# First loads, bank zeroing and the order of a few VectorE steps at the head of an eight-core chain of four image blocks

## The chip, the cores and the metric

The kernel runs on one Trainium2 chip, on 8 cores, one image of the batch on each. A core has five engines with instruction streams of their own: TensorE (PE) for matmuls, VectorE (DVE), ScalarE (ACT), GpSimd (POOL) and SyncE (SP). They wait for one another through semaphores. SP, ACT and POOL also issue DMAs, each on its own queue. The metric is the time of the slowest core in microseconds of the device; a profiled execution adds a span for each core, from its first instruction to its last.

## The reference, cut to what matters

Four blocks follow each other on an image of 128 channels and 32 x 32 places. The change touches only the first, a linear attention with two convolutions behind it. With n = 1024 places:

```python
Q, K, V = (1x1 convolutions of x by qw, kw, vw, with biases)
Qn, Kn = Q, K over their norms
agg_dom = einsum('bnk,bk->bn', Qt, Kn.sum(-1))
denom = 1.0 / (n + agg_dom + EPS)
vsum = V.sum(-1)
kv = einsum('bkn,bcn->bkc', Kn, V)
qkv = einsum('bnk,bkc->bcn', Qt, kv)
wv = (vsum[:, :, None] + qkv) * denom[:, None, :]
attn = einsum('oc,bchw->bohw', rw, wv) + rb
h = conv3x3(attn, c1w) + c1b
h = conv3x3(h, c2w) + c2b
return h * x + x
```

Behind it come a position attention with dilated depthwise convolutions, a state-space scan over rows and columns of a reduced image, and a deformable convolution, whose samples are gathered from a table in HBM by 72 indirect DMAs.

## The kernel before

The instructions of each engine are written out by hand, in one block for each engine, with a semaphore for each kind of result. An engine runs its list in order; a wait holds all that is behind it on the same engine. Many factors are kept as a rounded high part and a low part (`fp32r`), so that a product is three fast matmuls: high by high, high by low, low by high. The function `product` issues these.

The first stage goes as follows. ACT issues two loads of the first weights into the tile `wa`: columns 0 to 4C (keys' and queries' weights, `vw`, `rwT`), semaphore `wa_in`, and the rest (the biases `qb`, `rb`, `vb`, the identity and the keys' bias), semaphore `wb_in`. SP issues the image in two halves (`x_in`, `x_in1`), then the first convolution's weights into `cstage[0]` (`c1_in`); it then waits for the second image half and issues the rest of the weights (`wt_in`) and the second convolution's weights (`c2_in`).

TensorE starts with four calls of a filler, `early` (L372), which multiplies ones into a bank that nobody reads; each call is two matmul instructions. After `wa_in` it multiplies `vw` by `rwT` (L380), so that V comes out already turned by rw, calls the filler, waits for `wb_in`, multiplies v's bias by `rwT` (L383), calls the filler, waits for the first image half's high part (`xh`), calls the filler again, and waits for the low weights (`wl`). `keys_values(t)` (L358, inside `product`) then makes keys and values of tile t, 128 places, after the image's low part (`xl`). ACT makes the high parts of weights and image (L767, L769, L771, L775), VectorE the low ones (L916); VectorE adds the biases (L929) and ACT squares the keys and takes roots of their sums (L784, L800).

Next to come on TensorE are `query_norms` (L403), a column sum of squared queries; four matmuls of zeros into banks 0 to 3 (L421); `value_sums` (L411, L412), the sum of values over all places from VectorE's sum of the image, `xsum`; the key-value product over the eight tiles (L425); `vsums` (L431), which adds the value sums times the query norms to the output tiles in banks 0 to 3; the second half's `query_norms`; and `mixed_rows` (L437), which adds queries times the key-value product. Two tiles share a bank. As the banks were zeroed, all matmuls of `vsums` and `mixed_rows` add.

VectorE in that stretch makes `xsum` (L951), the low part of the first half's queries (L933, `query_low(0)`), then for each half of the tiles the reciprocal of the keys' norms (L956) and the scaling of the values by it (L937, `over_norm`; one instruction for the first four tiles, two for the others). Between the halves it copies the value sums out of their bank (L962, `rrow`), for which it waits for `rvr_ps`. ACT copies the key-value product (L806), then the first convolution's weights (L808, after `c1_in`), then takes a root of the second half's query norms (L788), for which `vsums(1)` waits. ACT's copy of the second convolution's weights is L816. Far behind are the gathers (L348), issued by POOL.

Of the kernel before, what the change touches and what calls it, by code (L numbers as in the profile page):

```python
# [13 lines left out]
CORES, C, H, W = 8, 128, 32, 32  # L14
# [19 lines left out]
ROUND = float(3 * 2 ** 22)  # L34


FIRST = [("kq", 2 * C), ("vw", C), ("rwT", C), ("qb", 1), ("rb", 1), ("vb", 1), ("ident", C), ("kb", C)]
REST = [("pwT", 3 * R), ("pwS", 3 * 96), ("dww", 27), ("dwb", 3), ("pwb", 3), ("sel", 96),
        ("coT", C), ("den", 1), ("winY", INNER), ("winG", C), ("dwr", TAPS * INNER), ("wd", C), ("wv", C), ("wout", C),
        ("w1", C), ("woff", 4 * 32), ("w2K", TAPS * CB), ("w3T", C), ("base", T * 18), ("sum4", CB),  # L40
# [16 lines left out]
def build(nc, x, first, rest, convs, table, out):  # L57
    with ExitStack() as ctx:
# [17 lines left out]
        def bank(i, n=1):  # L76
            return psum[:, i * HALF:(i + n) * HALF]
# [137 lines left out]
        def half_of(ap, h):  # L215
            return ap[:, h * HALF:(h + 1) * HALF]
# [39 lines left out]
        @block.sync  # L256
        def _(sp):
            sp.dma_start(half_of(xin, 0), half_of(x, 0)).then_inc(S["x_in"], 16)
            sp.dma_start(half_of(xin, 1), half_of(x, 1)).then_inc(S["x_in1"], 16)
            sp.dma_start(cstage[0], convs[:, 0:9 * C]).then_inc(S["c1_in"], 16)  # L260
            sp.wait_ge(S["x_in1"], 16)
            sp.dma_start(wt[:], rest).then_inc(S["wt_in"], 16)
            sp.dma_start(cstage[1], convs[:, 9 * C:18 * C]).then_inc(S["c2_in"], 16)

            tiles = table.rearrange("(t p) c -> p t c", p=QP)
            for n, (a, b) in enumerate(PIECES):
                if n == 1:
                    sp.wait_ge(S["quads_v"], 1)
                else:
                    sp.wait_ge(S["quads_a"], n // 2 + 1)  # L270
                sp.dma_start(tiles[:, a:b, :], quads[:, a:b, :]).then_inc(S["table_in"], 16)
            sp.wait_ge(S["ob"], 4)
            sp.dma_start(half_of(out, 0), half_of(res, 0)).then_inc(S["stored"], 16)
            sp.wait_ge(S["stored"], 16 * 2)
# [77 lines left out]
        def _(pe):  # L352
# [16 lines left out]
            def early(n=1):  # L369

                for _ in range(n):
                    mm(bank(3)[:, 0:256], ones[:], ones[:].unsqueeze(1).to_broadcast([128, 2, 128]), start=True, stop=True)  # L372

            def tile_of(t):
                return bank(t // 2)[:, 256 * (t % 2):256 * (t % 2) + C + 2]
# [2 lines left out]
            early(4)  # L378
            pe.wait_ge(S["wa_in"], 16)
            mm(bank(6)[:, 0:C], w("vw"), w("rwT"), start=True, stop=True).then_inc(S["wv_ps"], 1)  # L380
            early()
            pe.wait_ge(S["wb_in"], 16)
            mm(bank(7)[:, 0:C], vec("vb").to_broadcast([128, 128]), w("rwT"), start=True, stop=True).then_inc(S["vb_ps"], 1)  # L383
            early()
            pe.wait_ge(S["xh"], 1)
# [7 lines left out]
                product(bank(t % 4)[:, 0:2 * C], lambda i: xs[:, i, 128 * t:128 * (t + 1)],  # L393
                        lambda i: wkvq[:, i, 0:2 * C]).then_inc(S["kvt_ps"], 1)

            for h in range(2):
                for t in range(HT * h, HT * h + HT):
                    keys_values(t)
                product(bank(4 + h), lambda i: wkvq[:, i, 2 * C:3 * C], lambda i: half_of(xs[:, i, :], h)).then_inc(S["q_ps"], 1)

            def query_norms(b, h):
# [3 lines left out]
            def value_sums():  # L405
# [5 lines left out]
                    mm(out, xsum[:], wkvq[:, i, C:2 * C].bitcast(F32), start=i == 0, stop=False)  # L411
                mm(out, vbn[:], w("rwT"), start=False, stop=True).then_inc(S["rvr_ps"], 1)  # L412

            pe.wait_ge(S["vb_sb"], 1)
            query_norms(7, 0)
            pe.wait_ge(S["zeroed"], 8)
            pe.wait_ge(S["kvt_sb"], T)
            nothing = nm[:].rearrange("p a b -> p (a b)")[:, 0:128]
            for b in range(4):

                mm(bank(b), nothing, half_of(xs[:, 0, :], 0), start=True, stop=False)  # L421
            value_sums()
            for t in range(T):
                pe.wait_ge(S["kn"], 1 if t < HT else 2 + (t - HT) // 2)
# [3 lines left out]
            def vsums(h):  # L428
                pe.wait_ge(S["nrow"], h + 1)
                for t in range(HT * h, HT * h + HT):  # L430
                    mm(tile_of(t), nrow[0:1, 128 * t:128 * (t + 1)], rrow[:], start=False, stop=False)  # L431

            def mixed_rows(h):
                pe.wait_ge(S["ql"], h + 1)
# [323 lines left out]
        @block.scalar  # L758
        def _(act):
            a_ = nc.scalar.activation  # L760
            act.dma_start(wa[:, 0:4 * C], first[:, 0:4 * C]).then_inc(S["wa_in"], 16)
            act.dma_start(wa[:, 4 * C:FIRST_COLS], first[:, 4 * C:]).then_inc(S["wb_in"], 16)

            act.wait_ge(S["zeroed"], 1)
            a_(spare[:, 0:1], ones[:, 0:1], ACT.Sqrt)
# [145 lines left out]
        def _(dve):  # L911
# [37 lines left out]
                biased(t)  # L949
            dve.wait_ge(S["fold"], 5)  # L950
            v.tensor_reduce(xsum[:], fold[:, 0:128], AX_X, ALU.add).then_inc(S["xsum"], 1)  # L951
            query_low(0)
            for h in range(2):
                tiles = slice(HT * h, HT * h + HT)
                dve.wait_ge(S["krt"], h + 1)
                v.reciprocal(kvt[:, tiles, 2 * C:], kss[:, tiles].unsqueeze(2).to_broadcast([128, HT, 2])).then_inc(S["krn"], 1)  # L956
                dve.wait_ge(S["krn"], h + 1)
                dve.wait_ge(S["kvt_sb"], T)
                if h == 0:
                    over_norm(0, HT)  # L960
                    dve.wait_ge(S["rvr_ps"], 1)
                    v.tensor_copy(rrow[0:1, 0:C], bank(7)[32:33, 0:C]).then_inc(S["rrow"], 1)  # L962
                else:
                    over_norm(HT, HT + 2)
                    over_norm(HT + 2, T)
            dve.wait_ge(S["m2_sb"], 1)
            low(m2[:, 1, :], bank(6)[:, 0:C + 2], m2[:, 0, :]).then_inc(S["m2_sb"], 1)
            query_low(1)
# [377 lines left out]
```

## Time and profile before

| | us |
|---|---|
| median of 3 runs | 228.94 (228.55 to 229.57) |
| profiled execution, time | 227.87 |
| its spans on the 8 cores | 220.0 to 224.7 |
| slowest core in it | core 6, span 224.7 |
| outside that span (227.87 - 224.7) | 3.2 |
| busy on core 6: TensorE, weight loads, VectorE | 125.4, 77.8, 103.1 |
| busy on core 6: ScalarE, GpSimd | 49.5, 92.2 |

Spans start at a core's first instruction, and all times of rows count from there. Busy time is a sum over the whole span, in which different engines lead at different times; the last 100 us are the gathers and what follows them. The stage that the change touches is the first 25 us.

### The profile page before, as it was taken

To read this page: it belongs to the slowest core of one execution; us is meant where nothing else is said; L and a number is where in the kernel's file an instruction comes from. 1 tells how busy PE (TensorE), PEld (TensorE's weight loads), DVE (VectorE), ACT (ScalarE), POOL (GpSimd) and SP (SyncE) were. 2 spreads that over 40 slices of the span, in tenths; PEclk is the share of its full clock that TensorE was granted. 3 is DMA by queue.
4 is the path that set the end of the run, shared out by engine and by line. 5 is a ranking of instruction groups with operands and counts; after the bars stand their busy time and mean duration, and the time that the engine had idled before them with its cause. 6 is when DMAs were issued, how large, how long until landed. Compare 5 with 4: busy or idle time off the path is not lost.

```text
span 222.1 us, 1775 instructions; the slowest of 8 cores (220.0 to 224.7 us)
## 1 busy us (share of the span) xinstructions
PE 126.7 (57%) x605; PEld 78.8 (35%) x605; DVE 103.5 (47%) x236; ACT 49.5 (22%) x100; POOL 91.9 (41%) x111
## 2 busy tenths in 40 slices
PE   6799999999999999789988102020210202021140
PEld 4667877777654655347344100000000000000010
DVE  0394462412597872460665633344433344443532
ACT  2365230210758277631024000000000000000013
POOL 9910900000000000260040678777787877778700
PEclk9999999999999999999889555555555555555555
DMA  4680000000000000000003112111111111122102
GB/s 86 218 315 3 0 1 0 3 0 0 0 1 0 0 3 0 0 0 3 0 0 106 35 51 61 48 59 49 57 59 47 59 47 59 49 57 58 48 12 94
DMA packets 4809, 9.39 MB, mean 42 GB/s; under 512 B 1344, under 2 KB 2624, under 8 KB 4672
## 3 DMA queue, kind: packets, MB, share of 16 engines
q0 software_dynamic: 2304, 4.72, 7.2%
q1 hardware_dynamic: 2064, 3.90, 5.2%
q10 hardware_dynamic: 432, 0.66, 1.3%
q8 instruction: 5, 0.08, 0.1%
q14 instruction: 4, 0.03, 0.1%
HBM read 8.16 MB, written 1.11 MB: 42 GB/s over the span
## 4 chain that ended last, share of the span: by engine, by line
PE 45%; issue 19%; POOL 15%; DVE 13%; DMA 5%; ACT 2%; SPq 0%; DVEq 0%; ACTq 0%; POOLq 0%
POOL G L348 15%; PE psum L499 6%; PE psum L465 6%; PE psum L525 4%; DVE kvt L1221 4%; DMA wa<-in_first 3%; DVE G L1218 3%; PE psum L536 2%; PE psum L605 2%; PE psum L569 2%; PE psum L548 2%; PE psum L688 2%; PE psum L577 2%; PE psum L437 1%; PE psum L358 1%
## 5 line engine op out<-in xcount | busy, mean ns | idle before, releaser
L348 POOL DMA_INDIRECT G<-quad_table,ix x72 | 68.2, 947 | 25.4 <-issue 19.2
L749 PE MATMUL psum<-E,Y 128*128 128x256 f32 x16 | 9.7, 713 | 73.4 <-issue 64.7
L1218 DVE TENSOR_TENSOR G<-G,psum 128x512 f32<-128x512 f32 (+2 forms) x20 | 12.6, 632 | 48.6 <-DMA G<-quad_table,ix 48.4
L749 PEld LDWEIGHTS psum<-E,Y 128*128 128x128 f32 x16 | 4.0, 311 | 78.5 <-issue 69.1
L323 POOL TENSOR_TENSOR work<-x 128x256 f32<-128x256 f32 x2 | 1.5, 732 | 66.9 <-DVE x L1095 62.9
L903 ACT ACTIVATE kvt<-psum,bnb,bns 128x256 f32<-128x256 f32 x1 | 0.6, 564 | 91.0 <-PE psum L749 91.0
L1221 DVE TENSOR_REDUCE kvt<-G 128x128 f32<-128x512 f32 (+2 forms) x20 | 18.6, 932 | 0.7
L499 PE MATMUL psum<-attn,c 128*128 128x512 f32 x54 | 13.4, 409 | 0.4 <-ACT attn L822 0.4
L465 PE MATMUL psum<-attn,c 128*128 128x512 f32 x54 | 13.7, 410 | 0.0
L605 PE MATMUL psum<-xs,identr 128*128 128x512 f32 x37 | 13.2, 454 | 0.0
L499 PEld LDWEIGHTS psum<-attn,c 128*128 128x128 f32 x54 | 10.2, 190 | 3.3 <-issue 0.5
L465 PEld LDWEIGHTS psum<-attn,c 128*128 128x128 f32 x54 | 10.1, 190 | 2.7
L1057 DVE TENSOR_REDUCE mx<-psum 128x1 f32<-128x1024 f32 x8 | 9.2, 1216 | 1.1 <-PE psum L548 1.1
L525 PE MATMUL psum<-x1p,wf 128*96 128x512 f32 x36 | 9.1, 410 | 0.0
L339 POOL TENSOR_TENSOR res<-x 128x512 f32<-128x512 f32 x2 | 2.6, 1300 | 14.5 <-DVE x L1169 14.5
L605 PEld LDWEIGHTS psum<-xs,identr 128*128 128x128 f32 x37 | 7.4, 208 | 2.8 <-issue 1.4
L372 PE MATMUL psum<-ones 128*128 128x256 f32 x14 | 6.6, 633 | 1.0 <-POOL rrow L280 1.0
L569 PE MATMUL psum<-f 96*128 96x512 f32 x16 | 7.1, 446 | 0.0
L525 PEld LDWEIGHTS psum<-x1p,wf 128*96 128x96 f32 x36 | 5.9, 164 | 3.0
L1045 DVE COPY Y<-psum 32x512 f32<-32x512 f32 (+3 forms) x9 | 5.9, 654 | 2.2 <-PE psum L525 2.0
L308 POOL TENSOR_TENSOR c<-G,c 128x1152 fp32r<-128x1152 f32 x1 | 2.6, 2634 | 10.1 <-ACT c L808 10.1
L836 ACT ACTIVATE Y<-psum 32x512 f32<-32x512 f32 (+3 forms) x9 | 5.0, 561 | 3.0 <-PE psum L525 2.8
(239 smaller groups left out, 234.2 us busy)
## 6 DMA issues: line engine op xcount, KB each, us to landing
wt<-in_rest SPq DMA_DIRECT2D x1, 1307.5 KB, 7.3
G<-in_convs SPq DMA_DIRECT2D x2, 576.0 KB, 8.0
G<-quad_table,ix POOLq DMA_INDIRECT x72
xin<-in_x SPq DMA_DIRECT2D x2, 256.0 KB, 6.3
wa<-in_first ACTq DMA_DIRECT2D x1, 256.0 KB, 6.3
quad_table<-work SPq DMA_DIRECT2D x1, 256.0 KB, 2.4
out_x<-res SPq DMA_DIRECT2D x1, 256.0 KB
out_x<-res ACTq DMA_DIRECT2D x1, 256.0 KB
```

Source lines behind the costliest of these rows:

```text
L348: pool.indirect_dma_start(G[:, k, t, :], None, table, bass.IndirectOffsetOnAxis(ap=ix[:, TAPS * t + k:TAPS * t + k + 1], axis=0)).then_inc ...
L372: mm(bank(3)[:, 0:256], ones[:], ones[:].unsqueeze(1).to_broadcast([128, 2, 128]), start=True, stop=True)
L465: m = mm(bank(banks[h]), c1[:, i, tap * C:(tap + 1) * C], attn[:, j, dy + HR * h:dy + HR * h + HR, dx:dx + W], start=n[h] == 0, stop=n[h] ...
L499: m = mm(bank(banks[h]), cw[:, i, tap * C:(tap + 1) * C], attn[:, j, dy + HR * h:dy + HR * h + HR, dx:dx + W], start=n == 0, stop=n == 26)
L525: m = mm(bank(3 * h + n)[0:96, :], wf[:, i, dx].rearrange("p y r -> p (y r)"), x1p[:, part, image_rows(h), c0:c0 + W], start=dx == 0 and p ...
L569: mm(softmax_bank(9 * g + 1 + j), f3[:, 128 * j:128 * (j + 1)], half_of(f2, g), start=True, stop=True)\
L605: mm(bank(b), identr[:], half_of(xs[:, 0, :], 0), start=True, stop=True)
L749: mm(bank(2)[:, 0:T * CB], w2d[:, k, :], flipped[k], start=k == 0, stop=k == TAPS - 1).then_inc(S["conv_ps"], 1)
L1045: v.tensor_copy(Y[s, i, to, :], image(bank(3 * h + n)[s, :], W)[:, fr, :]).then_inc(S["Yv"], 1)
L1057: v.tensor_reduce(mx[:, t:t + 1], bank(b, 2), AX_X, ALU.max).then_inc(S["mx"], 1)
L1218: v.tensor_tensor(four, four, wq[:, a:b, k, :].unsqueeze(3).to_broadcast([128, b - a, 4, CB]), ALU.mult).then_inc(S["gw"], 1)
L1221: v.tensor_reduce(part.rearrange("p (t c) -> p t c", c=CB), four.rearrange("p t g c -> p t c g"), AX_X, ALU.add)\
```

## The change

Four edits come together. The vector `vb` moves in the first weight array ahead of `qb`, and the first of ACT's two loads takes one column more, so that it holds v's bias; TensorE then no longer waits for `wb_in` ahead of the bias product, and one call of the filler between the two products goes. SP waits for the second image half before it issues the first convolution's weights, where it waited behind them. The four zeroing matmuls go, with their waits for the zeroed tile and for all eight tiles' biases; the first matmul of `vsums` in each bank (the even tile's) carries the start flag instead. On VectorE, `query_low(0)` goes behind the first half's scaling, and the copy of the value sums goes behind both halves' scaling. The order of `keys_values` and queries on TensorE is written differently and stays the same.

```diff
-FIRST = [("kq", 2 * C), ("vw", C), ("rwT", C), ("qb", 1), ("rb", 1), ("vb", 1), ("ident", C), ("kb", C)]
+FIRST = [("kq", 2 * C), ("vw", C), ("rwT", C), ("vb", 1), ("qb", 1), ("rb", 1), ("ident", C), ("kb", C)]
...
             sp.dma_start(half_of(xin, 1), half_of(x, 1)).then_inc(S["x_in1"], 16)
+            sp.wait_ge(S["x_in1"], 16)
             sp.dma_start(cstage[0], convs[:, 0:9 * C]).then_inc(S["c1_in"], 16)
-            sp.wait_ge(S["x_in1"], 16)
             sp.dma_start(wt[:], rest).then_inc(S["wt_in"], 16)
...
             mm(bank(6)[:, 0:C], w("vw"), w("rwT"), start=True, stop=True).then_inc(S["wv_ps"], 1)
-            early()
-            pe.wait_ge(S["wb_in"], 16)
             mm(bank(7)[:, 0:C], vec("vb").to_broadcast([128, 128]), w("rwT"), start=True, stop=True).then_inc(S["vb_ps"], 1)
...
             pe.wait_ge(S["vb_sb"], 1)
             query_norms(7, 0)
-            pe.wait_ge(S["zeroed"], 8)
-            pe.wait_ge(S["kvt_sb"], T)
-            nothing = nm[:].rearrange("p a b -> p (a b)")[:, 0:128]
-            for b in range(4):
-
-                mm(bank(b), nothing, half_of(xs[:, 0, :], 0), start=True, stop=False)
             value_sums()
...
-                    mm(tile_of(t), nrow[0:1, 128 * t:128 * (t + 1)], rrow[:], start=False, stop=False)
+                    mm(tile_of(t), nrow[0:1, 128 * t:128 * (t + 1)], rrow[:], start=t % 2 == 0, stop=False)
...
-            act.dma_start(wa[:, 0:4 * C], first[:, 0:4 * C]).then_inc(S["wa_in"], 16)
-            act.dma_start(wa[:, 4 * C:FIRST_COLS], first[:, 4 * C:]).then_inc(S["wb_in"], 16)
+            act.dma_start(wa[:, 0:4 * C + 1], first[:, 0:4 * C + 1]).then_inc(S["wa_in"], 16)
+            act.dma_start(wa[:, 4 * C + 1:FIRST_COLS], first[:, 4 * C + 1:]).then_inc(S["wb_in"], 16)
...
             v.tensor_reduce(xsum[:], fold[:, 0:128], AX_X, ALU.add).then_inc(S["xsum"], 1)
-            query_low(0)
...
                 if h == 0:
                     over_norm(0, HT)
-                    dve.wait_ge(S["rvr_ps"], 1)
-                    v.tensor_copy(rrow[0:1, 0:C], bank(7)[32:33, 0:C]).then_inc(S["rrow"], 1)
+                    query_low(0)
                 else:
                     over_norm(HT, HT + 2)
                     over_norm(HT + 2, T)
+            dve.wait_ge(S["rvr_ps"], 1)
+            v.tensor_copy(rrow[0:1, 0:C], bank(7)[32:33, 0:C]).then_inc(S["rrow"], 1)
```

## Rows read from the trace of the kernel before

**Rows 1.** The list of cores: span and mean granted clock.
```profile
core 6: 224.7 us, clock 0.769
```

**Rows 2.** The chain that ended last, core 6, first 23 us: start, us, what.
```profile
1.19 7.14 DMA wa<-in_first
...
17.08 1.12 PE psum L421 x4
```

**Rows 3.** TensorE in order of time, core 6: start, duration, line, operation, tiles.
```profile
7.25 0.49 PE L380 MATMUL psum<-wa 128*128 128x128 f32 x2 [2.47 <-DMA wa<-in_first]
...
8.96 1.91 PE L372 MATMUL psum<-ones 128*128 128x256 f32 x4
10.31 2.31 PE L358 MATMUL psum<-wkvq,xs 128*128 128x256 f32 x12
```

**Rows 4.** The same stretch on core 4 (two rows), then core 0.
```profile
6.37 0.49 PE L380 MATMUL psum<-wa 128*128 128x128 f32 x2 [1.58 <-DMA wa<-in_first]
...
8.56 1.72 PE L358 MATMUL psum<-wkvq,xs 128*128 128x256 f32 x12
...
9.37 3.03 PE L358 MATMUL psum<-wkvq,xs 128*128 128x256 f32 x12
```

**Rows 5.** The key-value product on TensorE, core 6, then core 4.
```profile
18.88 2.18 PE L425 MATMUL psum<-kvt 128*128 128x130 f32 x16
...
16.81 2.18 PE L425 MATMUL psum<-kvt 128*128 128x130 f32 x16
```

**Rows 6.** The line of the gathers, core 6, then core 4: durations, first and last start.
```profile
L348 POOL DMA_INDIRECT G<-quad_table,ix x72: 943/947/1172, 123.4 to 212.4; - x72
...
L348 POOL DMA_INDIRECT G<-quad_table,ix x72: 940/944/1168, 121.2 to 210.0; - x72
```

**Rows 7.** All engines in order of time, core 6, 7 to 9.3 us.
```profile
7.95 0.62 ACT L771 ACTIVATE xs<-xin 128x512 fp32r<-128x512 f32 x1
...
8.17 0.33 SPq L262 DMA_DIRECT2D wt<-in_rest  x1
...
8.61 0.69 DVE L916 TENSOR_TENSOR xs<-xin,xs 128x512 fp32r<-128x512 f32 x1 [0.22 <-ACT xs L771]
```

**Rows 8.** Busy time by stretch, core 6; granted clock third from the end.
```profile
10.00:11.00 1.00, 1.00 (x5) 0.82 (x4) 0.00 (x0) 0.00 (x0) 1.00 (x2) 0.50 0.62 146
```

**Rows 9.** VectorE in order of time, core 6, then one row of ScalarE.
```profile
16.00 0.74 DVE L933 SCALAR_TENSOR_TENSOR q<-psum,wa,q 128x512 fp32r<-128x512 f32 x1
...
16.88 0.69 DVE L937 TENSOR_TENSOR kvt<-kvt 128x512 f32<-128x512 f32 x1
18.99 0.28 DVE L962 COPY rrow<-psum 1x128 f32<-1x128 f32 x1 [1.42 <-PE psum L412]
...
19.42 0.76 DVE L937 TENSOR_TENSOR kvt<-kvt 128x256 f32<-128x256 f32 x2
...
16.81 0.20 ACT L784 ACTIVATE kss<-kss 128x4 f32<-128x4 f32 x1
```

**Rows 10.** DMA issues, core 6: count, size of each, us from issue to landing.
```profile
G<-in_convs SPq DMA_DIRECT2D x1, 576.0 KB, 8.0
...
wt<-in_rest SPq DMA_DIRECT2D x1, 1307.5 KB, 7.6
G<-in_convs SPq DMA_DIRECT2D x1, 576.0 KB, 8.7
```

**Rows 11.** ScalarE in order of time, core 6: the convolutions' weights.
```profile
21.27 1.16 ACT L808 ACTIVATE c<-G 128x1152 fp32r<-128x1152 f32 x1
...
30.13 1.16 ACT L816 ACTIVATE c<-G 128x1152 fp32r<-128x1152 f32 x1
```

**Rows 12.** DMA: SP's queue on core 7, to 4.6 and 4.6 to 7 us; core 6, 4.6 to 7.
```profile
q1 hardware_dynamic: 225, 0.43, 52.0%
...
q1 hardware_dynamic: 171, 0.58, 70.1%
...
DMA packets 360, 0.62 MB, mean 258 GB/s; under 512 B 45, under 2 KB 129, under 8 KB 360
```

More of the change, by code:

```diff
@@ L394, in keys_values, with queries @@
                         lambda i: wkvq[:, i, 0:2 * C]).then_inc(S["kvt_ps"], 1)
-            for h in range(2):
-                for t in range(HT * h, HT * h + HT):
-                    keys_values(t)
+            def queries(h):
                 product(bank(4 + h), lambda i: wkvq[:, i, 2 * C:3 * C], lambda i: half_of(xs[:, i, :], h)).then_inc(S["q_ps"], 1)
@@ L412, in value_sums @@
                 mm(out, vbn[:], w("rwT"), start=False, stop=True).then_inc(S["rvr_ps"], 1)
+            for t in range(HT):
+                keys_values(t)
+            queries(0)
+            for t in range(HT, T):
+                keys_values(t)
+            queries(1)
             pe.wait_ge(S["vb_sb"], 1)
             query_norms(7, 0)
-            pe.wait_ge(S["zeroed"], 8)
-            pe.wait_ge(S["kvt_sb"], T)
-            nothing = nm[:].rearrange("p a b -> p (a b)")[:, 0:128]
-            for b in range(4):
-                mm(bank(b), nothing, half_of(xs[:, 0, :], 0), start=True, stop=False)
             value_sums()
```

## The prediction, made before the changed kernel ran

> **What bounds the kernel now.** I began with the list of cores: the time is that of the slowest one, core 6 with a span of 224.7 us [rows 1]. Then I followed the chain that ended last through the first 23 us of core 6. It starts with the load of the first weights' second part, which lands only at 8.33 us, goes through the product with v's bias and the filler matmuls into the first key and value products, and later through 1.12 us of zeroing matmuls [rows 2]. TensorE in order of time shows what late loads cost: core 6 begins its first products at 10.31 us, core 4 at 8.56 us [rows 3, 4]. To see whether a shift up there reaches the end I compared the same two cores further down. The key-value product starts at 18.88 us on core 6 and at 16.81 us on core 4, 2.07 us apart [rows 5]; the gathers at the end start at 123.4 and 121.2 us, 2.2 us apart [rows 6]. So a microsecond won ahead of 19 us is won at the end.
>
> **Part 1: v's bias in the first load, one filler call less.** Before, TensorE waits for the second part of the weights (8.33 us), does v's bias product, and then four filler instructions (two calls), 0.43 us apart, from 8.96 us; the first product starts behind them at 10.31 us [rows 2, 3]. Its data are ready earlier: ScalarE has rounded the first image half at 7.95 + 0.62 = 8.57 us, VectorE its low part at 8.61 + 0.69 = 9.30 us [rows 7]. After the change the bias product follows the first weight product (7.25 us) at once, and it and one filler call fit ahead of 8.57 us. The other call's two instructions stay behind the wait for that moment: 8.60 + 2 x 0.43 = 9.46 us, a little later than 9.30 us. So the first product moves from 10.31 to 9.46 us, by 0.85 us. Not all of that stays. From 10 to 11 us core 6 has half the granted clock (0.50, the 1.2 GHz level) [rows 8], and what moves into such a stretch runs slower: the twelve matmuls of the first four tiles take 3.03 us on core 0 and 1.72 us on core 4, which begins them earlier [rows 4]. If the clock comes back at the same moment as now, each microsecond of earlier start is worth 1.72 / 3.03 = 0.57 us. So this part is worth 0.85 x 0.57 = 0.48 us. The ends are 0 (where the low image half decides anyway) and 0.85 us (no slow stretch).
>
> **Part 2: no zeroing of banks.** Four matmuls over 512 columns leave the chain, with the waits ahead of them: 1.12 us [rows 2]. What is behind them, the value sums, can start at once: VectorE makes their input just ahead of the low query part, which starts at 16.00 us, and the zeroing starts only at 17.08 us [rows 2, 9]. The key-value product behind the sums would then start at about 18.88 - 1.12 = 17.76 us (times of this execution, without part 1). It needs the first four scaled tiles, which are there at 16.88 + 0.69 = 17.57 us even now [rows 9], and come sooner, because the low query part (0.74 us) goes behind them.
>
> **Part 3: the copy of the value sums and the low query part move.** VectorE now idles 1.42 us in front of that copy, until 18.99 us, and the second reciprocal and the other tiles' scaling (two instructions, 0.76 us, from 19.42 us) are queued behind it, though the root that they need is there at 16.81 + 0.20 = 17.01 us [rows 9]. In the new order I reckon from the same rows, with 0.2 us for a reciprocal (the second one fits between 18.99 + 0.28 and 19.42 us): the first from 16.0 us, scaling of four tiles to 16.9 us, the low query part to 17.6 us, the second reciprocal to 17.8 us, scaling to 18.6 us, the first of its two instructions to 18.25 us. The fifth tile is due at 17.76 us plus half of the 2.18 us that the product takes [rows 5], 18.8 us, so TensorE does not wait. The copy, 0.28 us, is done by 18.9 us, and its reader comes behind the whole product at about 19.8 us. Now the fifth tile's matmuls start just behind its scaling; this small hold goes, which I put at 0.1 us (ends 0 and 0.2). The start flags on the even tiles sit on the same instructions and cost nothing.
>
> **Part 4: the convolutions' weights wait for the image.** The first convolution's 576 KB go behind SP's wait, so they are issued at 8.17 us, where the rest of the weights are issued now [rows 7]; that rest and the second convolution's weights queue behind them. From issue to landing those 576 KB took 8.0 us at the start, with all else under way, and 1307.5 KB took 7.6 us behind the wait [rows 10], so they land by about 16.2 us. Their reader is ScalarE's copy, at 21.27 us now [rows 11] and at some 19.2 us after the other parts: 3 us of cover. The second convolution's weights, last in the queue, land at 8.17 + 0.33 + 8.7 = 17.2 us now, and later by 576 / 1307.5 of 7.6 us, 3.4 us, which is 20.6 us; they are read at 30.13 us [rows 10, 11]. So the wait itself costs nothing.
>
> What it may give lies with the other cores. Core 7 had moved 0.43 MB on SP's queue by 4.6 us, of 0.52 MB of image, and 0.58 MB more up to 7.0 us, so about 0.49 MB of it were convolution weights; in the same 2.4 us core 6 moved 0.62 MB in all and still waited for its first load [rows 12]. The trace does not say that the two share a path. If they do not, this gives nothing. If they do, the freed part of what both moved is worth up to 0.49 / (0.62 + 0.69) x 2.4 us = 0.9 us of landing; the nearest row agrees, core 4 with its first product at 6.37 us for core 6's 7.25 us [rows 3, 4]. Between the ends I take 0.7 us, nearer to that row, and 0.57 of it stays while the clock is at half: 0.4 us. The Trainium skill (HBM Reference, Specifications) says that two cores of a pair share the bandwidth of one HBM domain; by that this term would be at its upper end, 0.5 us, if 6 and 7 are such a pair.
>
> **The sum.** 0.48 + 1.12 + 0.1 + 0.4 = 2.1 us. Against the profiled execution's own time, 227.87 us, that gives 225.8 us. That execution lies 1.07 us under the median of the runs (228.94 us); nothing in the sum depends on this, so the forecast from the median is **226.8 us**. About 0.5%, 1.14 us, is what a measurement of this kernel can tell from no change.
>
> **The rivals.**
> *The late cores catch up.* If the held-back transfers let core 6's first load land as on core 4, its clock stays up too, and it becomes a core 4 with parts 2 and 3: 2.07 + 1.22 = 3.3 us less, 225.6 us. For it speaks that core 4's landing is only 0.9 us earlier and its twelve matmuls take 1.72 us [rows 4]. Against it: core 6's own loads share two queues with each other, and no row says that what holds them is the other core's.
> *The wait moves to VectorE.* If the second scaling comes later than I reckon, the key-value product waits for it where it waited behind the zeroing. The fifth tile's slack is 18.8 - 18.25 = 0.55 us; beyond that every delay counts in full. If one scaling's 0.76 us comes to stand on the path and part 4 gives nothing, 2.1 - 0.76 - 0.4 = 0.9 us are left: 228.0 us. Against it: the root is there at 17.01 us, before VectorE is free to use it [rows 9].
> *The weights come too late (slower).* On ScalarE a row of query norms, which the second half's mixed products need, is queued behind the copy of the first convolution's weights, so a late landing moves all that follows. It decides from 19.2 us, 11 us after the issue; a landing at 22.6 us takes 3.4 us and turns the gain into 1.3 us of loss, 230.2 us. Against it: 8.0 us from issue to landing at the busiest time. The Trainium skill (DMA: Bandwidth & Descriptors, Rules for kernel authors) advises to issue a transfer early and to wait for it late, against this edit. By its word the copy would lose cover; the rows above leave 3 us of it.
>
> **Chances.** Forecast 0.50 (its own range 226.0 to 227.6 us); late cores catch up 0.22; the wait moves, or the front gives nothing, 0.22; slower 0.06. Faster by over 0.5% (under 227.8 us) are the first two and a little of the third: 0.74; within 0.5% the rest of the third, 0.20; slower 0.06. The range, 225.2 to 228.3 us, takes in the second case and most of the third.
>
> **What would show it.** Part 1: the bias product right behind the first weight product, and the first product less than 0.3 us behind the low image half. Part 2: value sums that begin within 0.2 us of the query norms' end. Part 3: no idle time of VectorE in front of the copy, and scaling that ends before the product reaches its tile. Part 4: ScalarE's copy of the first convolution's weights without a wait for DMA, and first landings that lie closer together over the cores. I am wrong if TensorE idles ahead of the key-value product or in it, if the first load lands later than 7.2 us on the slowest core, or if the gathers' start moves by less than the key-value product's.

## The result and the profile after

The changed kernel took 225.57 us (median of four runs, 224.95 to 225.95) where the kernel before, run beside it, took 229.25 us: a ratio of 0.9868 with a 95% interval of 0.9829 to 0.9908. A second comparison, made later with the experiments, gave 225.73 us and a ratio of 0.9907 [0.9880, 0.9934]. So the change makes the kernel faster by 1% or a little more. Forecast were 226.8 us, 0.9907 of the median shown.

Single runs of this kernel differ in which core is the slowest. For the share of each edit I therefore also use the span averaged over the eight cores and over the runs of a kernel: 222.63 us before (63 runs beside the experiments), 219.78 after (10 runs), 2.85 less. The span of the slowest core alone, averaged in the same way, fell only from 224.80 to 222.62, 2.18 less; with ten runs after, this last average is known to 0.3 us. Where the other 0.67 us went is the second question of this study. Ratios and averages leave out slow runs (over 1.5% above the fastest of their kernel, or with four neighbouring cores longer at a lower clock), and the profiles with the zeroing back, with part 3 undone and with part 1 undone are of such runs, though the spans and clocks of their cores, at most 223.8 us and 0.755 to 0.779, are like those of the other profiles.

The list of cores of the profiled execution after (its own time is 225.68 us), three of its rows:

```profile
core 1: 218.0 us, clock 0.777
core 2: 223.4 us, clock 0.756
...
core 6: 223.1 us, clock 0.756
```

Core 2 is slowest, core 6, the slowest before, close to it, so the rows that follow are of core 6. TensorE in order of time; the columns are start, duration, line, operation and tiles, and in brackets the idle time ahead and what ended it. Line numbers moved a little: `vw` by `rwT` is L380, v's bias L381, the products L358, query norms L399, value sums L407 and L408, the key-value product L421, `vsums` L427, `mixed_rows` L433, the first convolution L461.

```profile
5.75 0.49 PE L380 MATMUL psum<-wa 128*128 128x128 f32 x2 [0.97 <-DMA wa<-in_first]
6.07 0.39 PE L381 MATMUL psum<-wa 128*128 128x128 f32 x2
...
7.94 1.67 PE L358 MATMUL psum<-wkvq,xs 128*128 128x256 f32 x12
...
13.42 0.59 PE L399 MATMUL psum<-G,ones 128*1 128x512 f32 x1
13.50 0.60 PE L407 MATMUL psum<-wkvq,xsum 128*1 128x128 f32 x4
...
14.37 2.35 PE L421 MATMUL psum<-kvt 128*128 128x130 f32 x16
...
21.68 2.45 PE L433 MATMUL psum<-m,q 128*128 128x130 f32 x12
```

Four things are to be seen against the kernel before. The first weight product starts at 5.75 us for 7.25, v's bias follows at once, and the first key and value product starts at 7.94 us for 10.31 and takes 1.67 us for 2.31 [rows 3]. The value sums start 0.08 us behind the *start* of the query norms, beside them, not behind them. The key-value product starts at 14.37 us for 18.88, but takes 2.35 us for 2.18 [rows 5]. And the last row is new: the second half's `mixed_rows` took 2.45 us; the same twelve matmuls took 1.53 us on core 1.

VectorE on core 6, and TensorE's weight loads for the key-value product, in the same columns:

```profile
13.36 0.19 DVE L951 RECIPROCAL kvt<-kss 128x8 f32<-128x8 f32 x1
13.59 0.69 DVE L933 TENSOR_TENSOR kvt<-kvt 128x512 f32<-128x512 f32 x1
14.20 0.75 DVE L929 SCALAR_TENSOR_TENSOR q<-psum,wa,q 128x512 fp32r<-128x512 f32 x1
14.86 0.20 DVE L951 RECIPROCAL kvt<-kss 128x8 f32<-128x8 f32 x1
15.09 0.76 DVE L933 TENSOR_TENSOR kvt<-kvt 128x256 f32<-128x256 f32 x2
15.88 0.28 DVE L961 COPY rrow<-psum 1x128 f32<-1x128 f32 x1
```

```profile
14.37 0.97 PEld L421 LDWEIGHTS psum<-kvt 128*128 128x128 f32 x8 [0.35 <-DVE kvt L933]
15.56 0.97 PEld L421 LDWEIGHTS psum<-kvt 128*128 128x128 f32 x8 [0.23 <-DVE kvt L933]
```

The 1.42 us of idle time in front of the copy [rows 9] are gone, and VectorE has no gap in this order. But now the weight loads of the product wait for the scaling of the values (L933): 0.35 us at the start, most of it beside the sums that TensorE is still doing (13.93 + 0.38 = 14.31 us), and 0.23 us in the middle. The scaling has become what ends last.

The convolutions' weights: SP's issue of the first convolution's load, and ScalarE's copy that reads it.

```profile
6.69 0.33 SPq L261 DMA_DIRECT2D G<-in_convs  x1
```

```profile
16.94 1.16 ACT L804 ACTIVATE c<-G 128x1152 fp32r<-128x1152 f32 x1
```

No bracket stands behind the copy: it waits for no DMA, though its load is issued 5 us later than before.

The granted clock of TensorE (last but two of the columns, 1.00 is the 2.4 GHz level) in stretches of core 6, then of core 1:

```profile
8.00:9.00 1.00, 1.00 (x9) 1.00 (x10) 0.32 (x1) 0.00 (x0) 0.82 (x3) 1.00 0.00 0
...
22.00:24.00 2.00, 2.00 (x12) 2.00 (x11) 0.60 (x2) 0.69 (x1) 1.53 (x2) 0.52 0.00 0
24.00:26.00 2.00, 2.00 (x6) 1.61 (x6) 1.25 (x3) 0.00 (x0) 0.00 (x0) 0.50 0.00 0
26.00:28.00 2.00, 2.00 (x8) 1.60 (x8) 0.00 (x0) 0.32 (x1) 0.00 (x0) 0.50 0.00 0
```

```profile
22.00:24.00 2.00, 2.00 (x15) 1.83 (x15) 1.33 (x5) 0.69 (x1) 1.53 (x2) 1.00 0.00 0
```

In its first products, where core 6 had half the clock before (10 to 11 us) [rows 8], it now has all of it (8 to 9 us). But from 22 us it has half, for 6.8 us in all, at the start of the first convolution; core 2 the same, core 1 and the other five cores not. The line of the gathers, core 6, then core 1:

```profile
L348 POOL DMA_INDIRECT G<-quad_table,ix x72: 940/944/1167, 121.8 to 210.7; - x72
```

```profile
L348 POOL DMA_INDIRECT G<-quad_table,ix x72: 940/944/1167, 118.7 to 205.1; - x72
```

On core 6 the key-value product came 4.51 us earlier and the gathers only 1.6 us [rows 5, 6]; 2.9 us were given back between. Core 1 did the same stretch, from the product's start to the gathers', in 118.7 - 14.3 = 104.4 us, core 6 in 121.8 - 14.4 = 107.4 us; core 0, also without the half clock there, took 104.4 us. That is the price of the 6.8 us at half clock: 3.0 us.

### The profile page after: what moved, and what is told of

Same layout as the page of the kernel before. It is cut to its first block, busy times and chain, and to the rows that moved or that the text cites. A ratio compares the mean times of both kernels' runs of the same rounds, so it can differ in the third digit from the quotient of the medians.

```text
span 220.3 us, 1762 instructions; the slowest of 8 cores (216.8 to 223.4 us)
## 1 busy us (share of the span) xinstructions
PE 125.4 (57%) x599; PEld 78.8 (36%) x599; DVE 103.7 (47%) x236; ACT 49.4 (22%) x100; POOL 91.6 (42%) x111
## 4 chain that ended last, share of the span: by engine, by line
PE 44%; issue 23%; DVE 22%; DMA 5%; ACT 2%; POOL 1%; DVEq 0%; SPq 0%; ACTq 0%; POOLq 0%
DVE kvt L1217 9%; PE psum L495 6%; PE psum L461 6%; DVE G L1214 6%; PE psum L521 4%; PE psum L532 2%; DVE E L1220 2%; DMA wa<-in_first 2%; PE psum L601 2%; PE psum L565 2%; PE psum L358 2%; PE psum L544 2%; PE psum L684 2%; PE psum L573 2%; POOL G L348 1%
## 5 line engine op out<-in xcount | busy, mean ns | idle before, releaser
L461 PE MATMUL psum<-attn,c 128*128 128x512 f32 x54 | 13.6, 409 | 0.0
L461 PEld LDWEIGHTS psum<-attn,c 128*128 128x128 f32 x54 | 10.1, 190 | 2.7
L372 PE MATMUL psum<-ones 128*128 128x256 f32 x12 | 5.7, 648 | 1.0 <-POOL rrow L280 1.0
```

The costliest lines, as they stand in the source:

```text
L461: m = mm(bank(banks[h]), c1[:, i, tap * C:(tap + 1) * C], attn[:, j, dy + HR * h:dy + HR * h + HR, dx:dx + W], start=n[h] == 0, stop=n[h] ...
```

## The experiments

The theories going in: each of the four parts gives a gain of its own size; against that, that all came from one of them (the earlier landings, say), or that the value sums' overlap with the norms, which the prediction did not have, carries it. The half clock at 22 us was a question by itself: does the lost zeroing cause it, or chance? Spans in this section are the averages over cores and runs described above; they are known to 0.1 to 0.2 us, and a difference of two to 0.2 or 0.3. Ratios are to the kernel before on the same chip.

**Part 4 undone in the changed kernel.**

```diff
-            sp.wait_ge(S["x_in1"], 16)
             sp.dma_start(cstage[0], convs[:, 0:9 * C]).then_inc(S["c1_in"], 16)
+            sp.wait_ge(S["x_in1"], 16)
```

> The changed kernel with part 4 alone undone: the first convolution's weights are issued ahead of SP's wait again. Theory (the held-back transfers are what lets the first loads land early): on the late cores the first weight load lands at 6.8 to 7.2 us again, where the changed kernel had 4.4 to 6.4 us on all eight, and the first product starts up to 1.5 us later there; the time against the kernel before is about 0.992 to 0.995, so some 1 to 2 us are lost against the changed kernel. Rival (the loads land late or early by chance of the execution): landings and time as in the changed kernel, ratio about 0.987.

Measured: 0.9933 [0.9890, 0.9975], span 220.46. The first weights land at 7.26 us on the latest core (6.37 in the changed kernel), and core 6 is back at half clock in its first products:

```profile
7.30 0.49 PE L380 MATMUL psum<-wa 128*128 128x128 f32 x2 [2.53 <-DMA wa<-in_first]
...
9.49 2.69 PE L358 MATMUL psum<-wkvq,xs 128*128 128x256 f32 x12
12.02 0.86 PE L358 MATMUL psum<-xs,wkvq 128*128 128x512 f32 x3
```

The part is worth 220.46 - 219.78 = 0.7 us here, through the landing and through the clock that stays up behind it.

**Part 4 alone in the kernel before** (the same two lines exchanged the other way).

> The kernel before with part 4 alone: the first convolution's weights go behind SP's wait. Theory (held-back transfers give early landings): the first weight load at 4.4 to 6.4 us on all cores, the key-value product 1 to 1.5 us earlier on the slowest core, ratio to the kernel before 0.992 to 0.996. Rival (chance): ratio 1.000 within 0.003 and first loads up to 7.2 us.

Measured: 0.9928 [0.9897, 0.9960], span 221.62, 1.0 us less than before. Landings are at 6.57 us or earlier. On core 6:

```profile
6.57 0.80 PE L380 MATMUL psum<-wa 128*128 128x128 f32 x2 [1.79 <-DMA wa<-in_first]
...
9.79 2.91 PE L358 MATMUL psum<-wkvq,xs 128*128 128x256 f32 x11
```

Without part 1 this core still has half clock and a first product 3.2 us behind the landing. Order of SP's queue alone makes the kernel faster; two experiments, from both ends, put it at 0.7 to 1.0 us.

**The zeroing back in the changed kernel** (four matmuls of zeros with their waits, and no start flag in `vsums`).

```diff
             query_norms(7, 0)
+            pe.wait_ge(S["zeroed"], 8)
+            pe.wait_ge(S["kvt_sb"], T)
+            nothing = nm[:].rearrange("p a b -> p (a b)")[:, 0:128]
+            for b in range(4):
+                mm(bank(b), nothing, half_of(xs[:, 0, :], 0), start=True, stop=False)
             value_sums()
...
-                    mm(tile_of(t), nrow[0:1, 128 * t:128 * (t + 1)], rrow[:], start=t % 2 == 0, stop=False)
+                    mm(tile_of(t), nrow[0:1, 128 * t:128 * (t + 1)], rrow[:], start=False, stop=False)
```

> The changed kernel with the four zeroing matmuls and their waits back, start flags off again. Theory of the prediction: four matmuls of 512 columns, 1.12 us on every core. Rival, from the trace after: without the zeroing the value sums, which use other columns of the array than the query norms, start 0.08 us behind these and run beside them; then the zeroing takes that away too, and from the start of the norms to the end of the key-value product it is 4.9 to 5.0 us in place of 3.31 us, 1.6 to 1.7 us on every core; ratio 0.993 to 0.995.

Measured: 0.9916 [0.9884, 0.9949], span 221.19, 1.4 us more than the changed kernel. TensorE on core 6:

```profile
12.71 1.02 PE L399 MATMUL psum<-G,ones 128*1 128x512 f32 x2
13.66 1.20 PE L423 MATMUL psum<-xs,nm 128*128 128x512 f32 x4
14.79 0.60 PE L407 MATMUL psum<-wkvq,xsum 128*1 128x128 f32 x4
...
15.53 2.05 PE L427 MATMUL psum<-kvt 128*128 128x130 f32 x16
```

With the zeroing between them, norms and sums stand one after the other, and from the norms' start to the product's end there are 4.88 us, for 3.31 in the changed kernel and 5.00 before. So with the zeroing, the new order on VectorE is worth 5.00 - 4.88 = 0.12 us, as forecast (0.1); without it the zeroing's place is worth 1.57 us, more than its own 1.13.

**Value sums on the same column of the array as the norms.** The sums are written to partition 0 of another bank in place of partition 32.

```diff
                 pe.wait_ge(S["vbn"], 1)
-                out = bank(7)[32:33, 0:C]
+                pe.wait_ge(S["kvt_sb"], T)
+                out = bank(3)[0:1, 0:C]
...
-            v.tensor_copy(rrow[0:1, 0:C], bank(7)[32:33, 0:C]).then_inc(S["rrow"], 1)
+            v.tensor_copy(rrow[0:1, 0:C], bank(3)[0:1, 0:C]).then_inc(S["rrow"], 1)
```

> The changed kernel with the value sums on partition 0 of a bank of their own, so that they use the same columns of the array as the query norms on partition 0; same instructions. If they run beside the norms because they lie on other columns (partition 32): here they start only behind the norms, 0.9 us or so after these in place of 0.08 us, and the key-value product starts 0.7 to 0.8 us later and ends about 0.5 us later, as VectorE holds it by 0.4 us now. If the overlap has another cause (the order alone): 0.08 us as before and no change.

Measured: 0.9875 [0.9807, 0.9943], span 220.21. Core 6:

```profile
12.71 1.02 PE L399 MATMUL psum<-G,ones 128*1 128x512 f32 x2
13.56 0.60 PE L408 MATMUL psum<-wkvq,xsum 128*1 128x128 f32 x4
...
14.31 2.05 PE L422 MATMUL psum<-kvt 128*128 128x130 f32 x16
```

The sums start 0.85 us behind the norms for 0.08, and the product 1.60 us behind them for 0.95: the overlap brings the product forward by 0.65 us. Of that 0.30 is given back, since the product then runs into VectorE (2.35 us for 2.05). Norms to product's end: 3.65 us, so the overlap is worth 0.34, and 0.4 in the span. That last figure is hardly clear of its error, and the interval of the ratio is too wide to see it there. The wait that this edit adds is not the cause: on VectorE the last of the biases that it waits for (L926) is done at 11.41 + 1.14 = 12.55 us and the sum of the image (L948) at 12.46 + 0.28 = 12.74 us, 0.82 us ahead of the sums.

The Trainium skill (TensorEngine Tiling (Array Packing), Tiling Modes, Key Properties) says that different tiles of the array can load weights and multiply in parallel, and that each is tied to its own output partitions. The two traces agree: 0.08 us apart with outputs on partitions 0 and 32, 0.85 us with both on partition 0.

**Part 3 undone in the changed kernel** (the low query part back ahead of both halves, the copy back between them).

```diff
             v.tensor_reduce(xsum[:], fold[:, 0:128], AX_X, ALU.add).then_inc(S["xsum"], 1)
+            query_low(0)
...
                     over_norm(0, HT)
-                    query_low(0)
+                    dve.wait_ge(S["rvr_ps"], 1)
+                    v.tensor_copy(rrow[0:1, 0:C], bank(7)[32:33, 0:C]).then_inc(S["rrow"], 1)
                 else:
                     over_norm(HT, HT + 2)
                     over_norm(HT + 2, T)
-            dve.wait_ge(S["rvr_ps"], 1)
-            v.tensor_copy(rrow[0:1, 0:C], bank(7)[32:33, 0:C]).then_inc(S["rrow"], 1)
```

> The changed kernel with part 3 alone undone: the low query part again ahead of the scalings, the copy of the value sums between them. Theory (with the zeroing gone it is VectorE that sets the key-value product, so its order now counts): the first scaled tiles come 0.7 us later, the product starts 0.7 us later and ends 0.4 to 0.5 us later; from the start of the norms to the product's end 3.7 to 3.8 us in place of 3.31 us. Rival (the prediction's: VectorE has slack, so its order is worth 0.1 us): 3.4 us.

Measured: 0.9929 [0.9890, 0.9967], span 220.38. Core 6:

```profile
14.72 0.59 PE L399 MATMUL psum<-G,ones 128*1 128x512 f32 x1
14.80 0.60 PE L407 MATMUL psum<-wkvq,xsum 128*1 128x128 f32 x4
...
16.29 2.05 PE L421 MATMUL psum<-kvt 128*128 128x130 f32 x16 [0.55 <-DVE kvt L933]
```

Here the sums overlap, and TensorE then stands 0.55 us in front of the product, for the scaling. Norms to product's end are 3.62 us; part 3 is worth 0.31 in this stretch (0.6 in the span), against 0.12 with the zeroing in place. So in the changed kernel undoing either the overlap or the order on VectorE costs about 0.3 us. The product's end is then the same to 0.03 us (3.65 and 3.62), which suggests that each brings its part only with the other; a kernel with neither was not run.

**Part 1 undone in the changed kernel** (the extra filler call and the wait for the second weights back).

```diff
             mm(bank(6)[:, 0:C], w("vw"), w("rwT"), start=True, stop=True).then_inc(S["wv_ps"], 1)
+            early()
+            pe.wait_ge(S["wb_in"], 16)
```

> The changed kernel with the wait for the second weight load and one filler call back between the two products; v's bias stays in the first load. Theory: from the landing of the first load to the first product 2.2 us on cores at full clock, as without it, since the image's low part decides there, and 3.2 to 3.3 us on cores whose TensorE is at half clock then, in place of 2.2 to 2.6 us; 0.4 us in the mean over cores. Rival (the prediction's, 0.85 us on every core with a late load): 3.1 us on all.

Measured: 0.9919 [0.9870, 0.9969], span 220.11, so the part is worth 0.3 us of span, not much more than its error. Core 6:

```profile
5.08 0.49 PE L380 MATMUL psum<-wa 128*128 128x128 f32 x2 [0.58 <-DMA wa<-in_first]
...
6.45 1.03 PE L372 MATMUL psum<-ones 128*128 128x256 f32 x4
7.27 1.64 PE L358 MATMUL psum<-wkvq,xs 128*128 128x256 f32 x12
```

On cores at full clock, like this one, the first product comes 2.2 us behind the landing, exactly as in the changed kernel: four fillers in 0.8 us fit into the wait for the image anyway. On cores at half clock it comes 3.21 to 3.27 us behind, where the changed kernel has 2.55 at most. In these eight cores, part 1 would help those alone.

**Two unread matmuls against the half clock.** In every profile that shows it the stretch of half clock begins 5.1 to 5.4 us behind the end of the key-value product. Ahead of it TensorE is busy, but with narrow products: `vsums` contracts over one partition, the norms have one output column. Two full matmuls, whose result nobody reads, go in behind them.

```diff
             vsums(1)
+            for _ in range(2):
+                mm(bank(7), xs[:, 0, 0:128], half_of(xs[:, 0, :], 0), start=True, stop=True)
             turned(0)
```

> The changed kernel with two matmuls of 512 columns added that nobody reads, between the second half's value-sum rows and the first turning back. Theory (the stretch of products with one row or one column lets the clock fall to half from some 5.3 us after the key-value product on some cores, which costs them 3 us): no core with that fall; each core without it 0.4 us longer; the mean of the slowest cores' spans 0.5 to 1 us shorter. Rival (the fall has another cause, idle time or the power of the chip): falls as often as without them, in about one core of ten, and all times 0.4 us longer.

Measured: 0.9926 [0.9893, 0.9958], span 220.28. None of the eight cores profiled shows the stretch, and the span over all cores is 0.5 us longer; no gain.

**All scaling ahead of the low query part.** The changed kernel's product waits for the scaling, and the low query part is needed only later.

```diff
                     over_norm(0, HT)
-                    query_low(0)
                 else:
...
             v.tensor_copy(rrow[0:1, 0:C], bank(7)[32:33, 0:C]).then_inc(S["rrow"], 1)
+            query_low(0)
```

> The changed kernel with the low query part behind the copy of the value sums, so that all scalings come first. Theory (VectorE holds the key-value product by 0.4 us between its fourth and fifth tile): the fifth tile is scaled by 15.0 us where it was 15.5 us, the product runs through in 2.1 us in place of 2.35 us, and 3.0 us pass from the start of the norms to its end, in place of 3.31 us; the mean span over cores falls by 0.3 us. Rival: something else then holds (the root of ScalarE, or the late low query part holds the second norms) and nothing moves.

Measured: 0.9911 [0.9877, 0.9944], span 219.69. Core 6:

```profile
14.82 0.59 PE L399 MATMUL psum<-G,ones 128*1 128x512 f32 x1
...
15.77 2.05 PE L421 MATMUL psum<-kvt 128*128 128x130 f32 x16
```

The product takes 2.05 us without a stop, and norms to its end 3.00 us for 3.31. The 0.3 us stand in the trace; in span and time (0.1 us of span) they are below what can be told.

**The changed kernel once more,** as yardstick for the next three.

> The changed kernel as it is, as the yardstick of the two runs beside it. Expected 0.985 to 0.990 of the kernel before (225.2 to 226.2 us), a mean span over the eight cores of about 219.7 us, and in the profile none to two cores with a stretch of half clock of some 7 us that begins 5.2 to 5.5 us behind the key-value product. If that stretch hangs on chance in a core's power and not on the program, single executions of this same kernel differ in which cores show it.

Measured: 0.9907 [0.9880, 0.9934], span 219.80. This profile has the half-clock stretch on core 2 alone. The execution above, of the same program, shows it on core 6 too: chance has a part in it.

**The image ahead of the weights.** On top of the scaling order of the kernel before last, ScalarE rounds the image half, which lands no later than the weights, before it rounds those; VectorE makes the low parts in the same order.

```diff
+            act.wait_ge(S["x_in"], 16)
+            a_(half_of(xs[:, 0, :], 0), half_of(xin, 0), ACT.Copy).then_inc(S["xh"], 1)
             act.wait_ge(S["wa_in"], 16)
...
-            act.wait_ge(S["x_in"], 16)
-            a_(half_of(xs[:, 0, :], 0), half_of(xin, 0), ACT.Copy).then_inc(S["xh"], 1)
             act.wait_ge(S["vb_ps"], 1)
...
             image_low(0)
+            dve.wait_ge(S["wh"], 1)
+            low(kq_of(1), kq_in, kq_of(0)).then_inc(S["wl"], 1)
+            dve.wait_ge(S["wh"], 2)
+            low(wkvq[:, 1, C:2 * C], bank(6)[:, 0:C], wkvq[:, 0, C:2 * C]).then_inc(S["wl"], 1)
```

> The order of the value scaling of e8, and ScalarE rounds the first image half ahead of the weights, VectorE makes its low part ahead of the weights' low parts. Theory one: since the image half lands no later than the first weights, the two weight copies only delay what the first product needs; then from the landing of the weights to the first product 1.9 to 2.0 us go by for 2.23 now, and the mean span over the cores falls by 0.2 to 0.3 us against the changed kernel with that order (219.4 us for 219.7). Rival: the low parts of the weights, now last on VectorE, are needed by the same first product, so the distance stays at 2.2 us or grows, and the span with it by up to 0.3 us.

Measured: 0.9874 [0.9842, 0.9906], 224.73 us and a span of 219.21; to the changed kernel beside it 0.9959 [0.9913, 1.0005]. Core 2, then core 3:

```profile
5.18 0.72 PE L380 MATMUL psum<-wa 128*128 128x128 f32 x2 [0.40 <-DMA wa<-in_first]
...
6.85 1.68 PE L358 MATMUL psum<-wkvq,xs 128*128 128x256 f32 x12
```

```profile
6.70 0.49 PE L380 MATMUL psum<-wa 128*128 128x128 f32 x2 [2.19 <-DMA wa<-in_first]
...
8.43 0.89 PE L358 MATMUL psum<-wkvq,xs 128*128 128x256 f32 x2
```

On the eight cores the first product stands 1.4 to 2.4 us behind the landing, 1.77 on average, for 2.36 in the changed kernel beside it. That is 0.6 us earlier, twice what was expected, and the span follows with 0.5 to 0.6. That it beats the changed kernel is likely, but the interval of the two, worked out from six runs of each, just takes in no change.

**One unread matmul** in place of the two, with all scaling ahead of the low query part.

> The order of the value scaling of e8, and one matmul of 128 by 512 whose result nobody reads between the second value sums and the first transposed query sums, where TensorE has only narrow products. Theory: the half clock that some cores show from 5.2 to 5.5 us behind the key-value product comes of these narrow products, and one full one keeps it off: no core with that stretch in the profile, each core 0.22 us longer, the slowest span over the runs 0.3 to 0.8 us below that of the changed kernel. Rival: the stretch comes by chance and one matmul more does not bear on it; then it shows on as many cores as before and the time is 0.2 us longer.

Measured: 0.9887 [0.9853, 0.9921], span 219.24, no core of eight with the stretch. Taken alone, this looked like the theory.

**Both together,** the image ahead of the weights and the one unread matmul.

> Both additions at once: the image half rounded ahead of the weights with the order of scalings of e8 and e10, and the one unread matmul of e11. Theory: the two add up; the first product comes 0.5 us earlier than in the changed kernel (1.5 to 1.8 us behind the landing of the first weights on cores at full clock), the matmul costs every core 0.22 us and keeps off the half clock behind the key-value product on all eight cores; 0.980 to 0.985 of the kernel before, some 224.0 us, 0.3 to 0.7 us under e10. Rival: the stretch of half clock comes by chance, then the matmul only costs 0.2 us and the time is at or above that of e10 (0.987).

Measured: 0.9853 [0.9809, 0.9898], 224.70 us, span 219.42. The filler's theory falls: three cores have the stretch. Core 6, TensorE in order of time, then its clock:

```profile
19.81 0.50 PE L450 MATMUL psum<-xs 128*128 128x512 f32 x1
20.14 0.82 PE L440 MATMUL psum<-wa,G 128*128 128x128 f32 x4
20.61 2.59 PE L433 MATMUL psum<-m,q 128*128 128x130 f32 x11
```

```profile
20.00:22.00 2.00, 2.00 (x12) 1.93 (x11) 0.00 (x0) 0.69 (x1) 2.00 (x2) 0.60 0.00 0
22.00:24.00 2.00, 2.00 (x9) 1.90 (x9) 1.11 (x4) 0.00 (x0) 0.09 (x1) 0.50 0.00 0
```

The unread matmul is there at 19.81 us and the clock falls at 20.4 all the same. The time does not differ from that of the kernel without it (224.73).

## Why the prediction was right or wrong, step by step

**Sign and size.** Faster by about 1% was forecast and measured; 225.57 us lies in the range, 1.2 us under the forecast, and the repeated ratio is the forecast's own, 0.9907. But this size came out of two misses against each other: the head of the kernel gained more than the sum said (2.85 us of span over all cores for 2.1), and the slowest cores gave some back.

**Part 1** (0.48). The steps held: v's bias product right behind the first weight product, the first product 0.15 us behind the low image half (7.10 + 0.69 = 7.79 us, 7.94), and where the load stays late the term is right. With part 4 undone core 6 has its weights at 7.26 us (7.21 before) and its first product at 9.49 us, for the 9.46 reckoned. In the changed kernel itself 3.10 us from landing to first product on core 6 became 2.23, 0.87 less for the 0.85 reckoned, but that is no proof of the term: with part 1 undone core 6, at full clock, also has 2.2 us. In the span the part measured 0.3, since once the loads come early only cores at half clock gain.

**The discount for the half clock** failed. The sum took 0.57 of each microsecond at the front, on the ground that the clock comes back at the same moment as before. In fact the clock did not fall in these products on core 6 (1.00 from 8 to 9 us, for 0.50 from 10 to 11 us before) nor on five of the other seven; the twelve matmuls took 1.67 us. This is what the first rival, the late cores that catch up, said; its condition came true and its 225.6 us is the measured time, in part by luck, since it too left out what follows here. With part 4 undone the clock is at half on core 6 again, and there the discount holds: the first product comes 0.82 us earlier than before (9.49 for 10.31), the queries behind these twelve matmuls only 0.44 us (12.02 for the 12.46 of the row below, of the kernel before). So on this core, in one execution of each, it was with the earlier landing that the discount failed.

```profile
12.46 0.87 PE L358 MATMUL psum<-xs,wkvq 128*128 128x512 f32 x3
```

**Parts 2 and 3** (1.12 and 0.1) were mis-sized. Together they measured 5.00 - 3.31 = 1.69 us. The step that failed is "the value sums can start at once", meant as behind the norms: they run beside the norms. The zeroing had kept the two apart. With the sums hidden, VectorE's scaling becomes the last to end, and its order, priced at 0.1 for a product that starts later, is worth 0.3. The reckoned 0.55 us of slack for the fifth tile does not exist: the product's weight loads wait for it 0.23 us, and the product takes 2.35 us for 2.05. That TensorE idles in the product was a named sign of the prediction's being wrong. So the second rival's wait is there, but on top of a gain that was not in the sum, not in place of one.

**Part 4** (0.4) was on the low side: 0.7 to 1.0. That two cores share a path was left open; the landings below speak for it. Whether a load lands early because the core's own bulk transfer is held back or its neighbour's was not separated, as every run holds back both; core 1 of the kernel before had its first weights at 4.45 us with its own transfer under way. The first landings lie between 4.44 and 6.37 us for 4.45 to 7.21, on average 5.54 for 6.49, and the clock discount, which had been taken off here too, did not apply. The slower rival has nothing for it: the load's reader does not wait.

**"A microsecond won ahead of 19 us is won at the end"** missed on two of eight cores, and the prediction had named this as a sign of its being wrong. On core 0, without half clock there, the product's start moved by 5.54 us and the gathers' by 5.32, and on the other five cores the two differ by 0.9 us at most. On cores 2 and 6 half clock at the first convolution took 3.0 us. Both are even cores, and those set the time (below). Such spells are not the only loss on the way: on cores 4 and 5 the gathers' start moved by 0.7 and 0.9 us less than the product's, without such a spell. How much of the 0.67 us that the slowest span gained less than the mean is due to the spells was not measured.

**What stays open** is why the clock falls there. It is not the missing zeroing alone: kernels with the zeroing show the same stretch at the same distance, on 2 of 24 profiled cores; those without it, and without unread matmuls, on 9 of 64. From so few, whether that is more often cannot be told. The mean granted clocks of all the runs averaged here say more. Twice the clock missing to 1.00, times the span, is a core's time at half clock; it is 107.5 us or more on 11 profiled cores, 8 of them with the stretch (6 cores with it lie lower). Over all these runs it is that long on 42 of 400 cores of the kernels without the zeroing and without unread matmuls, and on 16 of 696 of those with the zeroing; for the changed kernel and the same with the zeroing back, 8 of 80 and 2 of 96. So the missing zeroing seems to bring more of these spells; by what mechanism is open. One unread matmul does not keep it off (3 of 16 cores); with two, 0 of 8 cores prove little. By the same count of half clock it is 4 of 160 cores with unread matmuls, so they may make it rarer, but no kernel was found that gains from them.

## What to carry to other kernels

Where removing a step lets two others meet, price what they do beside each other, not only the removed step: here the two parts that were to give 1.22 us gave 1.69 for this reason. At the front of a kernel on all cores, first decide what must land first and let everything else wait for it, bulk loads above all: early issue of what is needed late cost 0.7 to 1.0 us. And carry a gain to the end core by core, since one stretch of half clock can cost more than any of these edits gains.

## What the runs showed of the hardware

**The first loads of cores 2k and 2k+1 land against each other.** In the twelve profiles with the convolutions' weights held back, the landing times of the first weights on the two cores of such a pair go against each other (correlation -0.54; 1.13 us apart on average); on neighbours that are no such pair (1 and 2, 3 and 4, 5 and 6) there is none (-0.01; 0.78 us apart), and no other way to put the eight cores in pairs gives as strong a one (-0.46 at most). That the two share a path is inferred from this. The earlier core of a pair lands at 5.08 us on average, the later at 6.21. The rows of cores 2 and 3 above are one such pair, with first weight products at 5.18 and 6.70 us. Which of the two is early changes from execution to execution. The Trainium skill (HBM Reference, Specifications) says that the two cores of a domain share its bandwidth; these landings agree.

**Gathers are longer on even cores.** From the first start to the last, 88.9 us on core 6 and 86.4 on core 1, with the same median of 944 ns. All fourteen profiles show it, 88.8 to 89.1 us on even cores and 86.3 to 86.5 on odd ones. So a late landing on an even core sets the time, while an odd one has some 2 us in hand: from the gathers' start to the end of the span it is 101.3 us on core 6 and 99.3 on core 1. In the changed kernel the slowest core was an even one in every run.

**The clock fell while TensorE was at work.** On core 6 of the changed kernel it had products without a gap from 14.4 us on, `vsums`, norms and `mixed_rows` among them, and from 22 to 24 us it was granted 0.52. The same products in the same order kept 1.00 on core 1.
